# A cross-attention, self-attention and mixture-of-experts block: GpSimd's work laid out anew, adding stores, deeper row buffers and 512-column chunks

## What was changed

- First stage: the piece of expert weights and its parts have two buffers each, with two semaphores each; the load of piece n+2 follows the split of piece n. Scatter positions and weights have two buffers, by batch. The base of the output is written into the tile of kept rows and has no tile of its own. In each sub-stage GpSimd now does rotations first, then normalising and splits, then weight pieces, the rows of the experts, base, the split of the maxima, values, scatters, and the last weight piece. Tables of sub-stages and of TensorE's units move with it. The padding of spare rows is spread over steps.
- Experts: gate and up weights lie side by side, so 1408 columns are taken as 512, 512 and 384 in place of four times 352, in a ring of four PSUM banks. The last chunk of the down weights (64 rows) has a high copy in its unused 64 rows, and the low part of the hidden values is placed there, so that it takes two passes in place of three.
- Experts: rows are loaded four tiles ahead in place of two. The gather, the addition and the store are one indirect DMA that adds to its target, with four buffers of its input.

```diff
-X_TURNS / C_TURNS ... 3: at(0, 52, 56), **{b: at(b - 3, 18, 22) for b in range(4, B)}}
+X_TURNS / C_TURNS ... 3: at(0, 52, 56), **{b: at(b - 3, 26, 30) for b in range(4, B)}}
...
-    count = lambda n: PIECES_IN_STEP.get(n // 8, (0, 0, 0, 2, 2, 1, 1, 2))[n % 8]
+    count = lambda n: PIECES_IN_STEP.get(n // 8, (0, 0, 0, 2, 3, 2, 1, 0))[n % 8]
...
-SCATTER_STAGES: LAST - 1: (stage(LAST, 3), stage(LAST, 4)), LAST: (stage(LAST, 7),) * 2}
+SCATTER_STAGES: LAST - 1: (stage(LAST, 4),) * 2, LAST: (stage(LAST, 7),) * 2}
...
-                    over(pool, m["w_in_ld"], (n + 1) * 16)
-                    over(pool, m["w_part_st"], n * 16)
+                    pool.wait_ge(w_in_ld[n % 2], (n // 2 + 1) * 16)
+                    over(pool, w_part_st[n % 2], n // 2 * 16)
...
-                    if n < E * len(pieces) - 1:
-                        load_piece(n + 1)
+                    if n < E * len(pieces) - 2:
+                        load_piece(n + 2)
...
+                    sp.dma_start(dst[TAIL:P, 0, last:WALL].bitcast(F32), w_split[e][0:TAIL, 0, last:WALL]).then_inc(m["w_ld"], 16)
...
-                    g_.indirect_dma_start(out=so_far[j % 2][:, :], out_offset=None, in_=out_rows,
-                                          in_offset=bass.IndirectOffsetOnAxis(ap=whose[j % OWNERS][:, 0:1], axis=0),
-                                          bounds_check=T - 1, oob_is_err=False).then_inc(far_ld[j % 2], 16)
...
-                    g_.tensor_tensor(more[j % 2][:, :], part[j % 2][:, :], so_far[j % 2][:, :], ALU.add).then_inc(m["added"], 1)
...
-                                          in_=more[j % 2][:, :], in_offset=None,
+                                          in_=part[j % OWNERS][:, :], in_offset=None, compute_op=ALU.add,
...
+                def free(q):
+                    j, k = divmod(q, len(CHUNKS))
+                    if q >= 0 and k < 2:
+                        pe.wait_ge(m["silu"], j * 2 + (k + 1))
+                    if q >= 0 and k:
+                        pe.wait_ge(m["hid"], j * 2 + k)
...
-                    for at, ps, used, done in ((0, gate_ps, "silu", "gate_mm"), (WG, up_ps, "hid", "up_mm")):
-                        for n in range(2):
...
+                    for k, (n0, n1) in enumerate(CHUNKS):
+                        free(3 * j + k - UP_RING)
+                        ps = chunk(j, k)[:, 0:n1 - n0]
...
-                        for a, w_ in PASSES:
+                        for a, w_ in PASSES if k < FC - 1 else PASSES[0:2]:
```

More of the change, by code:

```diff
@@ L43 @@
 ROWS = E * CAP + SPARE * P
-FH = F // 2
+CHUNKS = ((0, 512), (512, 1024), (1024, 2 * F))
+UP_RING = 4
+SEEN = CHUNKS[1][1] - F
 FC = (F + P - 1) // P
@@ L48 @@
 OWNERS = 4
+ROW_RING = 4
 WG, WD = DC * F, FC * D
@@ L140 @@
 X_TURNS = {1: at(-1, 2, 6), 2: at(-1, 50, 54), 3: at(0, 44, 48), **{b: at(b - 3, 4, 8) for b in range(4, B)}}
-C_TURNS = {1: at(-1, 10, 14), 2: at(-1, 66, 70), 3: at(0, 52, 56), **{b: at(b - 3, 18, 22) for b in range(4, B)}}
-X1_SUMS = {b: at(b - 2, 112, 128) for b in BATCHES} | {0: at(-1, 112, 114), 1: at(0, 46, 48), LAST: at(LAST - 2, 112, 114)}
+C_TURNS = {1: at(-1, 26, 30), 2: at(-1, 66, 70), 3: at(0, 52, 56), **{b: at(b - 3, 26, 30) for b in range(4, B)}}
+X1_SUMS = {b: at(b - 2, 124, 128) for b in BATCHES} | {0: at(-1, 112, 114), 1: at(0, 46, 48), LAST: at(LAST - 2, 112, 114)}
 X1_ENDS = {b: at(b - 1, 4) for b in BATCHES} | {0: at(-1, 116), 1: at(0, 50), LAST: at(LAST - 2, 116)}
@@ L152 @@
[L152 to L155, removed]
+ATT_TURNS = {b: at(b + 1, 52, 56) for b in BATCHES} | {LAST - 3: at(LAST - 2, 62, 66), LAST - 1: at(LAST - 1, 114, 118), LAST: at(LAST, 48, 52)}
@@ new lines @@
+WO_HALVES = {b: at(b + 1, 60, 66) for b in BATCHES} | {LAST - 3: at(LAST - 2, 70, 75), LAST - 1: at(LAST - 1, 122, 128), LAST: at(LAST, 56, 61)}
+H_SUMS = {b: at(b + 1, 63, 69) for b in BATCHES} | {LAST - 3: at(LAST - 2, 73, 78), LAST - 1: at(LAST - 1, 125, 131), LAST: at(LAST, 59, 64)}
+H_SQUARES = {b: at(b + 1, 71) for b in BATCHES} | {LAST - 3: at(LAST - 2, 80), LAST - 1: at(LAST, 5), LAST: at(LAST, 66)}
+HN2_TURNS = {b: at(b + 1, 90, 94) for b in BATCHES} | {LAST - 3: at(LAST - 2, 94, 98), LAST - 1: at(LAST, 18, 22), LAST: at(LAST, 78, 82)}
@@ L159 @@
+PLACES = {b: at(b + 1, 113, 115, 122) for b in BATCHES} | {LAST - 2: at(LAST - 1, 109, 110, 112), LAST - 1: at(LAST, 39, 40, 41),
                                                          LAST: at(LAST, 98, 99, 100)}
-XQ_STAGE = {b: stage(b - 4, 5) if b > 2 else stage(-1, 2) for b in range(2, B)}
+XQ_STAGE = {b: stage(b - 4, 4) if b > 2 else stage(-1, 2) for b in range(2, B)}
 X_STAGE = {1: stage(-1, 0), 2: stage(-1, 4), **{b: stage(b - 3, 2 + (b == 3)) for b in range(3, B)}}
-C_STAGE = {1: stage(-1, 1), 2: stage(-1, 5), **{b: stage(b - 3, 3 + (b == 3)) for b in range(3, B)}}
@@ L164 @@
-V_STAGE = {1: stage(-1, 1), **{b: stage(b - 3, 7) for b in range(2, B)}}
+C_STAGE = {1: stage(-1, 2), 2: stage(-1, 5), **{b: stage(b - 3, 3 + (b == 3)) for b in range(3, B)}}
+V_STAGE = {1: stage(-1, 1), **{b: stage(b - 3, 5) for b in range(2, B)}}
 XN_STAGE = {b: stage(b - 1, 0) for b in BATCHES} | {0: stage(-1, 7), 1: stage(0, 3), LAST: stage(LAST - 2, 7)}
 ROTATE_STAGES = {b: (stage(b, 0), stage(b, 1), stage(b, 1), stage(b, 2)) for b in REGULAR_OWN} | \
-    {b: (stage(i, s), stage(i, s), stage(i, s + 1), stage(i, s + 1)) for b, i, s in ((0, 0, 1), (LAST - 1, LAST - 2, 5), (LAST, LAST - 1, 1))}
@@ L168 @@
[L168 to L172, removed]
@@ L173 @@
-PIECES_IN_STEP = {-1: (0, 0, 1, 1, 1, 0, 1, 1), 0: (2, 0, 0, 0, 1, 2, 2, 2), LAST - 2: (0, 0, 2, 3, 1, 0, 0, 1),
-                  LAST - 1: (1, 0, 0, 1, 2, 2, 3, 2), LAST: (0,) * 8}
+    {b: (stage(i, s), stage(i, s), stage(i, s + 1), stage(i, s + 1)) for b, i, s in ((0, 0, 1), (LAST, LAST - 1, 1))} | \
+    {LAST - 1: (stage(LAST - 2, 4), stage(LAST - 2, 4), stage(LAST - 2, 5), stage(LAST - 2, 6))}
+HN2_STAGE = {b: stage(b + 1, 4) for b in BATCHES} | {LAST - 3: stage(LAST - 2, 5), LAST - 1: stage(LAST, 0), LAST: stage(LAST, 4)}
@@ new lines @@
+BASE_STAGE = {b: stage(b + 1, 5) for b in BATCHES} | {LAST - 1: stage(LAST, 1), LAST: stage(LAST, 5)}
+SCATTER_STAGES = {b: (stage(b + 2, 5), stage(b + 2, 6)) for b in BATCHES} | \
+    {LAST - 4: (stage(LAST - 2, 2), stage(LAST - 2, 3)), LAST - 3: (stage(LAST - 1, 2), stage(LAST - 1, 3)),
+     LAST - 2: (stage(LAST - 1, 7), stage(LAST, 0)), LAST - 1: (stage(LAST, 4),) * 2, LAST: (stage(LAST, 7),) * 2}
+PIECES_IN_STEP = {-1: (0, 0, 1, 1, 1, 1, 1, 1), 0: (2, 0, 0, 0, 1, 2, 2, 1), LAST - 2: (0, 0, 1, 2, 1, 0, 1, 1),
+                  LAST - 1: (2, 0, 0, 3, 3, 2, 1, 1), LAST: (0,) * 8}
@@ L273, in flamingo_block @@
     c_table = nc.inline_tensor(table_constants(), "c_table").ap()
-    pieces = [(w_, c * P, 1, n * WG + c * F, F) for n, w_ in enumerate((wg, wu)) for c in range(DC)]
+    pieces = [(w_, c * P, 1, (2 * c + n) * F, F) for n, w_ in enumerate((wg, wu)) for c in range(DC)]
     pieces += [(wd, k * P, 2, 2 * WG + k * D, 2 * D) for k in (0, 2)] + [(wd, k * P, 1, 2 * WG + k * D, D) for k in (4, 5)]
@@ L386, in flamingo_block @@
                 h_sq h_rstd h_norm h_base gap_r gap_exp hot_r
-                rank_r route scat w_in_ld w_part_st tab_ld pad_at pad""".split()
+                rank_r route scat tab_ld pad_at pad""".split()
             m = {n: sem("s_" + n, st) for n in names}
             s_stack = [sem(f"s_stack{g}", st) for g in range(G)]
+            w_in_ld, w_part_st = ([sem(f"s_{k}{n}", st) for n in range(2)] for k in ("w_in_ld", "w_part_st"))
             class Chain:
@@ L511, in load_kept @@
                     over(sp, m["h_base"], b)
+                    over(sp, m["base_st"], b * 16)
                     for n in range(2):
@@ L516, in send_base @@
                     sp.wait_ge(m["h_base"], b + 1)
-                    sp.dma_start(out_d[b], base[:, :, :]).then_inc(m["base_st"], 16)
+                    sp.dma_start(out_d[b], kept[:, 0, :, :]).then_inc(m["base_st"], 16)
                 def first_step(step):
@@ L589, in body @@
                         load_stack(step.half(2), 0)
-                    if i == 0:
-                        for n in range(SPARE):
+                    if 0 < i < LAST - 1:
+                        for n in range((i - 1) * SPARE // (LAST - 2), i * SPARE // (LAST - 2)):
                             sp.dma_start(rows_in[E * CAP + n * P:E * CAP + (n + 1) * P, :], padding[:, :]).then_inc(m["ld_pad"], 16)
@@ L1340, in base_rows @@
                 def base_rows(b):
-                    over(pool, m["base_st"], b * 16)
+                    pool.wait_ge(m["h_norm"], b + 1)
                     aux_free(pool, "wo", b, DC - 1)
                     pool.wait_ge(m["kept_ld"], (b + 1) * 32)
-                    chain.link(g_.tensor_scalar(base[:, :, :], h[:, :, :], gate[:, 1:2], 0.0, ALU.mult, ALU.add))
-                    g_.tensor_tensor(base[:, :, :], base[:, :, :], kept[:, 0, :, :], ALU.add).then_inc(m["h_base"], 1)
```

(75 more changed lines are left out.)

115 lines of the change are left out of this document (55 added, 60 removed).

## What the kernel has to compute

```python
# x, ctx: (8, 512, 256) f32; 16 heads of 16; 8 experts, top 2, hidden width 704
x = x + tanh(g_xattn) * cross_attention(layernorm(x), ctx, ctx)
n = layernorm(x)
h = n + attention(rmsnorm(n, g1), wq, wk, wv, wo)          # causal, rotary
t = rmsnorm(h, g2)
# moe: top-2 of softmax(t @ w_router), weights renormalised
g = silu(einsum('td,xdh->txh', t, wg))
u = einsum('td,xdh->txh', t, wu)
eo = einsum('txh,xhd->txd', g * u, wd)
y = h + einsum('txd,tx->td', eo, combine)
x = x + tanh(g_ffn) * y
```

## Baseline

| what | before |
|---|---|
| time, median of 3 runs (lowest, highest) | 1697.88 us (1690.8, 1701.33) |
| profiled execution, its own time; its span | 1698.72 us; 1696.9 us |
| PE (TensorE) busy, share of the span | 1478.2 us, 87% |
| DVE (VectorE) / ACT (ScalarE) / POOL (GpSimd) busy | 968.0 / 781.3 / 968.0 us |
| PE busy, 394 to 526 us (a step of the first stage) | 120.86 of 132.00 us; POOL 97.42 |
| PE busy, 1120 to 1180 us (between the stages) | 13.97 of 60.00 us |
| PE busy, 1400 to 1600 us (experts) | 191.98 of 200.00 us; POOL 76.62 |

### One profiled run, no edit

The page is one execution under the profiler, slowest core; times in us unless marked ns, Lnnn a source line. Parts: engine busy times, 40 slices in busy tenths (PEclk is TensorE's granted clock), DMA queues, the critical chain, the costliest instruction groups (busy, mean ns, idle before and its releaser), DMA issues. The chain is left out here.

```text
span 1696.9 us, 33058 instructions
## 1 busy us (share of the span) xinstructions
PE 1478.2 (87%) x9936; PEld 940.2 (55%) x9936; DVE 968.0 (57%) x2187; ACT 781.3 (46%) x1781; POOL 968.0 (57%) x1288
## 2 busy tenths in 40 slices
PE   2999997998998999898998996733999999999997
PEld 1232333444344344344444453422999999999997
DVE  4887757658658757657756554231444444444443
ACT  1575654664665664564564563411333333333332
POOL 7465856855966966866859665541334333433343
PEclk9899999899999999999999998856999999999999
DMA  7555366553554655564553545216141443244110
GB/s 198 151 155 161 95 191 177 171 158 127 171 176 151 177 177 158 154 177 135 164 182 100 169 129 170 99 63 249 57 147 60 152 148 126 93 148 155 59 60 29
DMA packets 112508, 238.41 MB, mean 140 GB/s; under 512 B 20623, under 2 KB 74771, under 8 KB 110294
## 3 DMA queue, kind: packets, MB, share of 16 engines
q1 hardware_dynamic: 76050, 147.65, 29.1%
q0 software_dynamic: 22656, 78.48, 13.6%
q10 hardware_dynamic: 13636, 10.18, 2.3%
HBM read 144.14 MB, written 93.14 MB: 140 GB/s over the span
## 5 line engine op out<-in xcount | busy, mean ns | idle before, releaser
L975 DVE TENSOR_REDUCE neg<-max_ps 128x1 f32<-128x512 f32 (+3 forms) x864 | 545.4, 665 | 341.8 <-PE max_ps L656 206.9
L861 ACT ACTIVATE probs<-key_ps 128x512 f32<-128x512 f32 (+3 forms) x1024 | 499.0, 519 | 406.7 <-PE key_ps L673 208.3
L653 PE MATMUL max_ps<-k_stack,q_stack 96*128 96x512 bf16 (+3 forms) x1024 | 366.2, 361 | 41.8 <-DVE neg L975 28.0
L670 PE MATMUL key_ps<-q_stack,k_stack 99*128 99x512 bf16 (+3 forms) x1024 | 358.8, 352 | 20.7 <-ACT probs L861 15.7
L653 PEld LDWEIGHTS max_ps<-k_stack,q_stack 96*128 96x128 bf16 x1024 | 102.8, 100 | 256.4 <-DVE neg L975 154.5
L1654 PE MATMUL y_ps<-weights,hidden_t 128*128 x1278 | 170.3, 288 | 4.5 <-issue 3.0
L670 PEld LDWEIGHTS key_ps<-q_stack,k_stack 99*128 99x128 bf16 x1024 | 103.0, 101 | 126.4 <-ACT probs L861 65.7
L1630 PE MATMUL gate_ps<-weights,rows_t 128*128 x852 | 156.2, 332 | 6.8 <-DMA weights<-w_split 4.0
L1654 PEld LDWEIGHTS y_ps<-weights,hidden_t 128*128 128x128 f32 x1278 | 157.4, 193 | 6.7 <-issue 6.7
L1501 POOL TENSOR_TENSOR more<-part,so_far 128x256 f32<-128x256 f32 x71 | 51.8, 730 | 175.7 <-issue 125.0
L1554 DVE TENSOR_TENSOR hidden<-silu,up_ps 128x352 f32<-128x352 f32 x142 | 74.0, 521 | 136.7 <-PE up_ps L1630 136.7
(11 more groups left out here) (203 smaller groups left out, 2187.6 us busy)
## 6 DMA issues: line engine op xcount, KB each, us to landing
w_split<-w_parts POOLq DMA_DIRECT2D x32, 704.0 KB
weights<-w_split SPq DMA_DIRECT2D x8, 2816.0 KB, 10.9
weights<-w_split SPq DMA_DIRECT2D x8, 1280.0 KB, 13.1
rows<-rows_in ACTq DMA_DIRECT2D x71, 129.0 KB
w_split<-w_parts POOLq DMA_DIRECT2D x16, 512.0 KB
kept_sb<-kept SPq DMA_DIRECT2D x16, 512.0 KB, 6.2
parts_cross_k<-parts_k SPq DMA_DIRECT2D x48, 128.0 KB
parts_cross_q<-parts_q SPq DMA_DIRECT2D x48, 128.0 KB
```

The source lines that it names most:

```text
L653: r = mm(ps[:, 0:keys], q_stack[g][0:KROWS, hd, qt * P:(qt + 1) * P], k_stack[g][0:KROWS, hd, 0:keys], start=True, stop=not own)
L670: r = mm(ps[:, q0:S], k_stack[g][0:KROWS + NEGROWS, hd, kt * P:(kt + 1) * P], q_stack[g][0:KROWS + NEGROWS, hd, q0:S], start=True, stop=no ...
L861: act.activation(probs[:, kt % 2, hd, q0:S], key_ps[j % 2][:, q0:S], ACT.Exp).then_inc(m["exp_done"], 1)
L975: v.tensor_reduce(neg[:, g % 2, hd - place_:hd + 1, qt], scores, op=ALU.max, axis=AX.X, negate=True).then_inc(m["max_red"], many)
```

## Expected

The prediction took TensorE to set the expert stage's time and GpSimd's attention-stage waits mostly not to bound the step. It summed 12 + 9 + 4 - 3 + 8 = 30 us saved, so 1668 us, range 1644 to 1688 us.

## Measured

Run time went down by 4.5%.

| what | before | after |
|---|---|---|
| time, median (lowest, highest) | 1697.98 us (1690.8, 1701.33) | 1619.76 us (1617.12, 1622.65) |
| ratio, 95% interval | | 0.9545 [0.951, 0.958] |
| span of the profiled execution | 1696.9 us | 1614.5 us |
| first request of expert weights | 1156.8 us | 1106.6 us |
| mean interval between tiles (second tile to the last) | 7.15 us | 6.73 us |

A forecast was written before the change was run, and what follows sets the result against it.

The forecast's parts named there:

- the expert tiles' matmuls: Expert stage, TensorE: wider gate and up chunks save 0.05 us a tile, packed down tail about 0.12; about 12 us over 71 tiles.
- earlier rows: Expert stage: TensorE stands 10.7 us waiting for rows requested too late; loading four tiles ahead takes nearly all, 9 us.
- the tail: Kernel's end: the last store waits behind gather and addition; the adding store goes out at once, 4 us less.
- a loss of 3 us between the stages: Between stages: all but one of the last batch's scatters stand behind its rows, delaying its base and scatter; some 3 us.
- the first (attention) stage: GpSimd's 61.2 us store waits mostly don't bound; moved units may remove TensorE's 16.1 us context-turn wait; half counted, 8 us.
- The rival way: Attention stage: work before the maxima split loses 6 us in some seven steps, about 1710 us; slower by over 1% 0.05.

## Review

### Why the prediction was wrong

The direction held and the size didn't: 1668 us were forecast, with 1644 to 1688 us as the range, and 1619.76 us were measured. The sum had 12 us for the expert tiles' matmuls, 9 us for earlier rows, 4 us for the tail, a loss of 3 us between the stages and 8 us for the first (attention) stage; the profiles show 5.9, 22.8, 2.1, a loss of 3.3 and some 53 us.

**The main cause, missed.** The prediction said that GpSimd's 61.2 us of waiting for its weight stores were idle time of an engine that mostly doesn't bound the step, and counted 8 us for the whole attention stage. That step failed. The first expert weights were requested 50 us earlier, and the second buffer for the weight pieces carries most of it: with one buffer again in the changed kernel 40 us were lost (1660.19 us), with the old tables and order of GpSimd's work in addition 46 us (1665.83 us), while the old tables and order with two buffers lost only 13.5 us (1633.25 us). The wait was idle time, but in program order the split of the row maxima, on which the next scores hang, and the rows for the next batch stood behind it. TensorE waited up to 10.39 us at a time for the maxima. GpSimd was busy for less than three quarters of a step (97.42 of 132.00 us) and still set its end.

**The clock's share, not in the sum.** Gaps were priced by their own length. In the first stage TensorE's idle time fell by 27.6 us, and the busy time of the same 6386 instructions by another 22.5 us, as the granted clock rose from 0.93 to 0.95 of 2.4 GHz. One group of 16 score units shows it: 17.5 us at a mean clock of 0.80 before, 12.9 us at 1.00 after, with only 1.5 us less idle time. The Trainium skill, "TensorE: Matmul & The Clock Gate", section "HAM oscillation — how this bites in real kernels", says that waits between bursts of matmuls let the engine fall back to the lower clock, so that each next burst starts slow. By that rule the trace agrees in part: a wait of 2.38 us for rows in the expert stage was followed by 1.2 GHz for 3.41 us, and the matmuls behind it took 3.56 us in place of 2.31 us; but only three of the seven waits for rows in that stage (1.82, 1.84 and 2.38 us) were followed by the lower clock, and one of 2.07 us was not.

**Rows ahead: the mechanism right, the size too small.** 9 us were forecast from the 10.7 us that TensorE stood waiting for rows. The stalls cost 22.8 us (69 intervals of 7.15 us in place of the undisturbed 6.82 us): 11.6 us are the waits for rows, 4.8 us are short gaps right behind them, and the rest is slower matmuls, with the clock at 1.2 GHz behind three of the seven stalls. With the rows two tiles ahead alone put back the kernel took 1642.77 us, 23 us more. The Trainium skill, "DMA: Bandwidth & Descriptors", section "Issuing engines are not separate DMA queues", says that transfers issued from different engines share the same DMA engines and interleave; the trace agrees, as the rows that ScalarE requested were late where SyncE had just requested an expert's weights: weights at 1490.51 us, rows at 1495.41 us, the end of TensorE's wait at 1503.70 us.

**The adding store: more than its 4 us.** The prediction held that GpSimd's chain of gather, addition and store was not the limit, and gave the edit only the tail. The tail gained 2.1 us, since the adding store itself takes 0.54 us longer to issue and the kernel ends about 1 us later behind it. But with the chain put back and the rows four ahead the kernel lost 36 us (1655.75 us), 25.4 of them between tiles: the chain needs 6.2 us a tile undisturbed and 10.3 us behind a request of weights, against 6.73 us of TensorE's. Rows ahead and adding stores were both needed; either one alone put back brings the stalls back, by a different way. Their prices therefore don't add: 19.5 us between tiles for the rows and 25.4 us for the chain, where the kernel before, which has both, lost 22.8 us to stalls.

**The chunks and the shorter tail of the down weights: half of the forecast.** 12 us were forecast, 5.9 us measured (69 intervals, 6.82 to 6.735 us undisturbed). Gate and up took 3.93 us a tile in 24 matmuls and 3.93 us in 18 (6 ns less in the mean): the columns set the time, and there was next to no overhead to save where 0.05 us had been put. The packed tail gave 0.08 us a tile in the mean where 0.12 us had been put, as the 17 matmuls left take 0.124 us each in place of 0.121. With rows two tiles ahead the same 17 took 0.120 us each and an undisturbed tile 6.68 us, so that 0.05 us a tile of the shortfall came in with the deeper row buffers; why is open. The Trainium skill, "TensorE: Matmul & The Clock Gate", section "Wait — 56ns, not 53.3ns?", gives a fixed cost of about 2.5 ns a matmul above its columns; an estimate by the Trainium skill is 15 ns a tile for six matmuls fewer, which the measured 6 ns neither confirms nor excludes, since the same 18 matmuls took 10 ns longer with rows two tiles ahead.

**The loss between the stages: right.** 3 us were forecast, because the scatters now stand ahead of the last base and the last scatter. From the start of the last score matmul to the first request of weights it took 55.7 us before and 59.0 us after; the last base started 28.7 and then 36.0 us behind that matmul, the last batch's scatter 36.9 and then 39.9 us. With the old tables and order put back it was 55.3 us.

**The rival way, seen once.** The prediction's way to a slower kernel was that weight pieces and row work ahead of the split of the maxima would cost 6 us in each of some seven steps. With one buffer that is what happens: in four steps TensorE stood 2.0 to 6.8 us before the maxima, and one gap late in the stage was 21.2 us. With two buffers one gap of 10.19 us is left, which GpSimd's work ahead of the split makes almost without a wait for stores. With two buffers and the old tables and order the longest such gap was 4.7 us, so the new order has this price, though it gains 13.5 us on the whole.

### What to carry to other kernels

An engine that is idle a quarter of the time can still bound a stage: look at what stands behind its wait in program order, and whether another engine waits for that. Price a gap of TensorE at its length and at the slower matmuls around it; here the second part was almost as large as the first. Two edits that remove stalls at the same spot should be tried apart from each other, since each may be worth nothing without the other.

### What the runs showed of the hardware

- The adding indirect store of 128 rows of 256 floats took 1.56 us on GpSimd, the plain one 1.02 us, and the kernel ended 5.4 us after the last one's issue in place of 4.4 us.
- Small transfers are late behind a large one. Loads of rows (129 KB) landed 2.1 us after their issue in the median, and 6.5 to 8.1 us after it when they were the first behind the request of a later expert's weights (4 MB); a gather went from 2.8 to 6.9 us.
- At the same program the time of a stage with gaps isn't fixed: three kernels with the same first stage reached its end at 1100.7, 1106.6 and 1110.8 us. Between the first and the last turn of split maxima (43.8 us to 1023.4, 1029.5 and 1033.7 us) their TensorE spent 34, 56 and 58 us at 1.2 GHz (summed from the records of the granted clock), with idle times of 75.4, 76.5 and 76.9 us; the spread is in the clock and hardly in the waits.
- In the expert stage after the change TensorE was busy without a gap and held 2.4 GHz over all 69 intervals; but for the last they lie between 6.73 and 6.76 us.
- Undisturbed tiles of one program differ with the buffer they use: 6.79 and 6.85 us by turns before, 6.67 and 6.68 us by turns with two buffers of rows after the change, and a cycle of four from 6.73 to 6.75 us with four.
